# Forward transform of the next image moved into the convolution of the present one, its statistics read from a second load, rows stored in pair order

## The chip, the cores and the metric

One core of a Trainium2 chip runs the kernel. The metric is device time in microseconds (us). TensorE is PE in the profile and its weight loads PEld; VectorE is DVE, ScalarE is ACT, SyncE is SP. SP issues nearly every DMA.

## The reference, cut to what matters

Two layers act on a tensor of 8 images of 512 x 512 pixels with 16 channels, float32.

```python
M = dct_matrix(16)
# layer 0
Ahat = einsum('Ddc,kc->Ddk', weight, M)          # weight: 512 x 512 x 16
Xhat = einsum('Ndnc,kc->Ndnk', gn(x), M)
Chat = einsum('Ddk,Ndnk->NDnk', Ahat, Xhat)
x = x + einsum('NDnk,kc->NDnc', Chat, M)
# layer 1: 3 x 3 convolution, 16 channels to 16, padding SAME
x = x + conv(gn(x), filters) + bias
# gn: per image, 8 groups of 2 channels, mean and variance over all pixels, eps 1e-5
```

## The kernel before

A column of 8 pixels times 16 channels fills the 128 partitions, so an image of 512 columns is 64 groups (`NG`), numbered g, and a step on one group handles a 128 x 512 tile. The whole image lies in SBUF in the tile `image` (`Z`), one bank-wide slot of 2 KB a partition for each group. Products are done in two float16 parts (high and low) in three passes. The order of the work is written out by hand, engine by engine, with semaphores.

An introduction runs once. The first block loads the weights and finds scales. The second (lines 378 to 462) transforms the weights: for each g PE transposes four 128 x 128 pieces (L398), ACT copies (L426), PE multiplies by the transform (L408), ACT writes the high part to `stage` (L435), DVE the low part (L449, two instructions), and SP stores 256 KB to DRAM (`a_split`, L386). L435 and L449 write each row's place in pair order, through `paired` and `natural`, so even and odd rows come apart. After every eighth group SP loads one of eight 2 MB parts of image 0 into the freed slots (`load_natural`, L300), and DVE takes statistics of it (L241), eight instructions for each part.

Then `image` runs once per image, seven times as a loop and once alone, as one block with a barrier at its end. Its stages:

- F, the forward transform (L586 to L607). For each g: four transposes (L590), a centring copy out of PSUM to the ring `transposed` (`xt`, 8 slots) by ACT for even g (L711) and by DVE for odd g (L751), four float32 products with the scaled transform (L605), the high part by ACT (L717) and the low part by DVE (L757), both written over the group's slot of `image`. SP stores the centred tiles, two groups a DMA (`keep`, L481). Transposes run two groups ahead; transposes and products have four PSUM banks each.
- M, the channel products (L611 to L624). For each of 16 channels k: 48 matmuls of 128 x 512, evacuated by two copies each on ACT (L721, L722) and DVE (L761, L762) over the same slots. SP loads the weights of channel k, 1 MB in two DMAs, as soon as channel k-2 is finished (`load_a`, L473), into a ring of two.
- B, the inverse transform (L637 to L648), with the sum with x taken by DVE (L774) from tiles that SP brings back (`restage`, L488), and statistics of the sum (L768). A chain of small instructions (L796 to L848) turns them into scales.
- C, the convolution (L663 to L701). It has 17 regions of 32 columns with two halves each, so 34 steps, which this text numbers n. ACT normalises each group twice (L735, L738) and DVE makes the low part (L857, `split`), into the ring `arena` of 12 groups. PE runs 54 full-array matmuls (L682) and 27 pairs on half arrays (L691, L696) in a full step, into one of three pairs of banks (`PAIR_BANKS`), DVE writes the result (L886), and SP stores it (L554). When the next image exists, SP also loads it by 2 MB parts into slots of `image` that C has used up (L300), and DVE takes its statistics between the regions (L241). At the end follow the means, moments, variances and the scaled transform for the next image (L251 to L282), with two small matmuls (L286, L290) and one square root on ACT (L294).

What a reader should keep in mind of the order: an engine does its list in order, so all of a region's groups are split (`split_goal`) before the region's two results are written. The ring of 12 makes the split of group g wait for the steps that still read slot g - 12.

```python
# C on the vector engine, one region (L863 to L892)
split_to(split_goal(j))
x_stats_of(dve, tx, i, groups)        # 4 or 8 instructions, where due
for h in range(HALVES):
    dve.wait_ge(c_product, n + 1)
    # result of step n
```

Of the kernel before, what the change touches and what calls it, by code (L numbers as in the profile page):

```python
# [34 lines left out]
PAIR_BANKS = 3  # L35
# [3 lines left out]
REGION_LAG = TH // 2  # L39
HSLOTS = 12  # L40
# [66 lines left out]
def build(nc, x, weight, filters, bias, consts, out):  # L107
    ctx = ExitStack()
    with ctx:
# [22 lines left out]
        xt = sb("transposed", [P, XTS, BANK])  # L132
        con = sb("constants", [P, CONST_N])
# [19 lines left out]
        a_scale, a_unscale, x_negmean, bias_p = (cols(1) for _ in range(4))  # L153
# [21 lines left out]
        w_in = [sem(f"w_in{i}") for i in range(NG // 8)]  # L175
        a_in = [sem(f"a_in{i}") for i in range(2)]
# [15 lines left out]
        x_dve, x_pe, x_act = sem("x_dve"), sem("x_pe"), sem("x_act")  # L192
# [72 lines left out]
        def x_scales(dve, t):  # L265
# [16 lines left out]
            t.done(nc.vector.tensor_scalar(dct_r[:, :], cst["dct"], x_r, x_f, ALU.mult, ALU.mult))  # L282

# [94 lines left out]
        with nc.Block() as block:  # L378
# [35 lines left out]
            def paired(a):  # L414
                return a.rearrange("p (h r i) -> p h i r", h=HALVES, r=2)

            def natural(a):
                return a.rearrange("p (h i r) -> p h i r", h=HALVES, r=2)

            @block.scalar  # L420
            def _(act):
# [7 lines left out]
                for g in range(NG):  # L429
# [11 lines left out]
            def _(dve):  # L441
                t = Tally(x_dve)

                for g in range(NG):
                    dve.wait_ge(f_hi, g + 1)
                    low = None
                    for h in range(HALVES):
                        half = slice(h * 2 * P, (h + 1) * 2 * P)
                        low = nc.vector.scalar_tensor_tensor(  # L449
                            a_stage[:, g % AS, 1, half].rearrange("p (r i) -> p i r", r=2),  # L450
                            f_bank(g)[:, half].rearrange("p (i r) -> p i r", r=2), a_scale,
                            a_stage[:, g % AS, 0, half].rearrange("p (r i) -> p i r", r=2),
                            ALU.mult, ALU.subtract)
                    low.then_inc(f_lo, 1)
# [23 lines left out]
        def keep(sp, m):  # L478

            i = 2 * m % XTS  # L480
            sp.dma_start(t_dram[:, 2 * m:2 * m + 2, :, :].rearrange("p g r i -> p (g r i)"),  # L481
                         xt[:, i:i + 2, :].rearrange("p g w -> p (g w)")).then_inc(xt_kept[m % (XTS // 2)], 16)

# [10 lines left out]

        Y_EARLY = 3 * NG // 4
        Y_MEAN = NG + 4 + 1
        Y_MOMENT, Y_VARIANCE = Y_MEAN + 3, Y_MEAN + 7
        Y_SHIFT = Y_VARIANCE + 5

# [13 lines left out]
        RG = RW // TW  # L513

        def split_goal(j):

            return min(RG * (j + 1) + min(3 + RG * j, 2 * RG - 1), NG)


        LOAD_AT = {min(j for j in range(NG) if split_goal(j) >= 8 * (i + 1)): i for i in range(NG // 8)}  # L520
        NREG = W // RW + 1

        def image(b, following):

            with nc.Block() as block:
                @block.sync
                def _(sp):
                    load_a(sp, 0)
                    load_a(sp, 1)
                    for m in range(NG // 2):  # L530
                        sp.wait_ge(f_even, m + 1)
                        sp.wait_ge(f_odd, m + 1)
                        keep(sp, m)
                    for i in range(XTS // 2):
                        sp.wait_ge(xt_kept[i], 16 * (NG // XTS))
                    restage(sp, 0)
                    restage(sp, 1)
                    for k in range(2, C):
                        sp.wait_ge(m_product, k - 1)
                        load_a(sp, k)  # L540
                    for j in range(2, NB):
                        sp.wait_ge(b_sum, GB * (j - 1))
                        restage(sp, j)
                    for j, w0, w1, _ in regions():
                        if following is not None and j in LOAD_AT:
                            sp.wait_ge(c_lo, 8 * (LOAD_AT[j] + 1))
                            load_natural(sp, x[following], LOAD_AT[j], x_in)
                        for h in range(HALVES):
                            n = HALVES * j + h
                            sp.wait_ge(c_out, n + 1)  # L550
                            dst = out[b, 2 * P * h:2 * P * (h + 1), w0:w1, :]\
                                .rearrange("b (i r) w k -> i (b r) (w k)", r=2)
                            src = out_stage[:, n % STAGES, 0:2 * (w1 - w0) * C].rearrange("p (r w) -> p r w", r=2)
                            sp.dma_start(dst, src).then_inc(stored[n % STAGES], 16)  # L554
                    for r in range(STAGES):
                        sp.wait_ge(stored[r], 16 * len(range(r, HALVES * NREG, STAGES)))

                def wait_slot(eng, g, transposed, product):
                    eng.wait_ge(transposed, g + 1)
# [365 lines left out]
```

## Time and profile before

| | us |
|---|---|
| median of 3 runs | 4368.67 (4364.77 to 4379.13) |
| profiled execution, own time | 4364.45 |
| profiled execution, span | 4362.7 |
| PE busy | 3762.1 (86%) |
| PE weight loads busy | 2648.1 (61%) |
| DVE busy | 2532.3 (58%) |
| ACT busy | 1820.9 (42%) |
| DMA | 712.38 MB, 163 GB/s in the mean |

The span is what the profiler recorded from the first to the last instruction; the execution's own time is 1.75 us more. The granted clock of TensorE is 0.963 in the mean over the span, where 1 is 2.4 GHz and 0.5 is 1.2 GHz. Busy time counts records, and records of one engine can overlap. A row of the windows below has the stretch (us from the start of the span), its length, then busy us and count of records of PE, PEld, DVE, ACT and POOL, the granted clock, the mean busy share of the DMA engines, and GB/s. A row of a timeline has start, length, engine, line, operation, and in brackets the idle time before it with what ended it.

### The profile page before, as it was taken

Reading aid. Unit: us, or ns where it says so; the run is one execution under the profiler, and the core shown is the slowest. Engines: PE = TensorE matmul, PEld = TensorE weight load, DVE = VectorE, ACT = ScalarE, POOL = GpSimd, SP = SyncE. Lnnn points to the kernel's source line nnn. Section 1 sums busy time; section 2 is a strip of 40 time slices with the busy share of each in tenths; the row PEclk is TensorE's granted clock in tenths of the full one; section 3 lists DMA queues with packets and bytes.
Section 4 is the critical chain, followed back from the end, with each engine's and each line's share of the span. In section 5 each row is a group of like instructions: output and inputs, shape, how many; then the busy total and the mean of one; then the engine's idle time right before and its main releaser. Section 6 shows DMA issues by size and latency. Waiting matters only on the chain. (4 is left out here: it accounts for less than half of the span.)

```text
span 4362.7 us, 99987 instructions
## 1 busy us (share of the span) xinstructions
PE 3762.1 (86%) x43494; PEld 2648.1 (61%) x43494; DVE 2532.3 (58%) x3951; ACT 1820.9 (42%) x2706; POOL 0.2 (0%) x4
## 2 busy tenths in 40 slices
PE   2569988899779997799888997889977999789989
PEld 1256458844568456774478545884567845686459
DVE  5973188713786158741787227861478516873176
ACT  2963147412545136431374214550254413643147
POOL 0000000000000000000000000000000000000000
PEclk9989999999999999999999999999989999999999
DMA  7654268533675256742676436843467425764264
GB/s 191 180 189 153 85 135 263 205 126 101 160 235 204 102 122 188 233 162 97 135 224 215 136 94 150 260 187 115 113 168 238 181 106 127 203 224 154 79 136 158
DMA packets 598902, 712.38 MB, mean 163 GB/s; under 512 B 33040, under 2 KB 463120, under 8 KB 598416
## 3 DMA queue, kind: packets, MB, share of 16 engines
q1 hardware_dynamic: 595856, 705.38, 54.3%
q8 instruction: 358, 5.87, 0.6%
q14 instruction: 128, 1.05, 0.1%
q10 hardware_dynamic: 2560, 0.08, 0.0%
HBM read 420.14 MB, written 285.21 MB: 162 GB/s over the span
## 5 line engine op out<-in xcount | busy, mean ns | idle before, releaser
L620 PE MATMUL banks<-image,arena 128*128 128x512 f16 x6144 | 1327.5, 379 | 11.3 <-DVE image L757 11.3
L620 PEld LDWEIGHTS banks<-image,arena 128*128 128x128 f16 x6144 | 600.5, 98 | 735.8 <-DVE image L757 12.8
L761 DVE COPY image<-banks 128x512 f32<-128x512 f32 x128 | 88.5, 692 | 1173.6 <-PE banks L620 1173.6
L682 PE MATMUL banks<-taps_hi,arena 128*128 128x96 f16 (+2 forms) x9216 | 611.5, 205 | 85.0 <-DVE arena L857 41.1
L647 PE MATMUL banks<-transposed,idct_scaled 128*128 128x512 f32 x1024 | 532.2, 602 | 63.5 <-DVE image L774 59.2
L721 ACT ACTIVATE image<-banks 128x512 f32<-128x512 f32 x128 | 76.4, 597 | 1203.7 <-PE banks L620 1203.7
L682 PEld LDWEIGHTS banks<-taps_hi,arena 128*128 128x128 f16 x9216 | 517.6, 100 | 96.7 <-issue 53.3
L682 PE MATMUL banks<-taps_lo,arena 128*128 128x96 f16 (+2 forms) x4608 | 553.9, 204 | 18.6 <-issue 18.5
L605 PE MATMUL banks<-dct_scaled,transposed 128*128 128x128 f32 x4096 | 545.9, 277 | 0.0
L735 ACT ACTIVATE arena<-image,small 128x512 f16<-128x512 f32 x512 | 413.1, 807 | 240.1 <-PE banks L696 230.7
L605 PEld LDWEIGHTS banks<-dct_scaled,transposed 128*128 128x128 f32 x4096 | 504.1, 194 | 0.3
L728 ACT ACTIVATE transposed<-banks 128x512 f32<-128x512 f32 x512 | 304.0, 597 | 430.9 <-PE banks L633 430.9
L757 DVE TENSOR_TENSOR image<-banks,image 128x512 f16<-128x512 f32 x512 | 354.1, 692 | 178.0 <-ACT image L717 177.9
L774 DVE TENSOR_TENSOR image<-banks,stage 128x512 f32<-128x512 f32 x512 | 347.9, 680 | 153.3 <-DMA stage<-x_transposed 116.3
L857 DVE TENSOR_TENSOR arena<-image,arena 128x512 f16<-128x512 f32 x512 | 340.5, 691 | 141.3 <-ACT image L738 139.9
L633 PEld LDWEIGHTS banks<-constants,image 128*128 128x128 f32 x2048 | 255.2, 141 | 273.2 <-issue 255.0
L738 ACT ACTIVATE image<-image,small 128x512 f32<-128x512 f32 x512 | 410.2, 801 | 0.0
L717 ACT ACTIVATE image<-banks 128x512 f16<-128x512 f32 x512 | 305.7, 597 | 233.4 <-PE banks L605 233.4
L590 PE MATMUL banks<-constants,image 128*128 128x128 f32 x2048 | 317.1, 281 | 46.7 <-issue 40.5
L696 PE MATMUL banks<-taps_hi,arena 64*128 64x96 f16 (+2 forms) x4608 | 330.6, 200 | 29.7 <-issue 29.5
L691 PE MATMUL banks<-taps_hi,arena 64*128 64x96 f16 (+2 forms) x4608 | 329.8, 200 | 24.2 <-issue 24.2
L768 DVE BATCH_NORM_STATS2 y_stats<-image 128x6 f32<-128x512 f32 x512 | 349.1, 683 | 0.0
(101 smaller groups left out, 4596.8 us busy)
## 6 DMA issues: line engine op xcount, KB each, us to landing
image<-in_x SPq DMA_DIRECT2D x256, 512.0 KB, 7.0
arena<-a_split SPq DMA_DIRECT2D x256, 512.0 KB, 4.1
x_transposed<-transposed SPq DMA_DIRECT2D x256, 512.0 KB, 2.6
stage<-x_transposed SPq DMA_DIRECT2D x512, 256.0 KB, 5.0
out<-stage SPq DMA_DIRECT2D x240, 512.0 KB, 5.1
image<-in_L_conv_weight SPq DMA_DIRECT2D x32, 512.0 KB, 7.5
a_split<-stage SPq DMA_DIRECT2D x64, 256.0 KB, 2.9
out<-stage SPq DMA_DIRECT2D x16, 480.0 KB, 3.1
```

The costliest lines, as they stand in the source:

```text
L605: last = nc.tensor.matmul(ps[:, AHEAD + g % 4, c * P:(c + 1) * P], xt[:, g % XTS, rows], dct_r[:, :], start=True, stop=True)
L620: last = nc.tensor.matmul(bank, a_ring[:, k % 2, c, w_part, o * P:(o + 1) * P], Z16[:, :, c, x_part, k, :], start=(c == 0 and w_part == 0 ...
L647: nc.tensor.matmul(ps[:, AHEAD + g % 4, :], idct_s[:, :], xt[:, g % XTS, :], start=True, stop=True).then_inc(b_product, 1)
L682: nc.tensor.matmul(banks[r][:, at * C:(at + hi - lo) * C], h_ring[:, g % HSLOTS, s, u, at_row:at_row + P], t_part[:, r, lo * C:hi * C], st ...
L691: nc.tensor.matmul(banks[0][:, at * C:(at + hi - lo) * C], h_ring[lower, g % HSLOTS, s, u, at_row - 1:at_row - 1 + P], t_part[lower, 2, lo ...
L696: last = nc.tensor.matmul(banks[1][:, at * C:(at + hi - lo) * C], h_ring[upper, g % HSLOTS, s, u, at_row + 1:at_row + 1 + P], t_part[upper ...
L735: nc.scalar.activation(h_ring[:, g % HSLOTS, 0, :, 1:PAIRS + 1], Z[:, g, :].rearrange("p (u i) -> p u i", u=2), ACT.Identity, bias=h_shift ...
L738: nc.scalar.activation(Z[:, g, :], Z[:, g, :], ACT.Identity, bias=h_shift, scale=h_scale).then_inc(c_norm, 1)
L757: nc.vector.tensor_tensor(f_part(g, 1), f_out(g), f_part(g, 0), ALU.subtract).then_inc(f_lo, 1)
L768: t.done(nc.vector.bn_stats(ystat[:, g, :], Z[:, g, :]))
L774: nc.vector.tensor_tensor(Z[:, g, :], ps[:, AHEAD + g % 4, :], stage[:, j % 2, i, :], ALU.add)\
L857: nc.vector.tensor_tensor(h_ring[:, g % HSLOTS, 1, :, 1:PAIRS + 1], Z[:, g, :].rearrange("p (u i) -> p u i", u=2), h_ring[:, g % HSLOTS, 0 ...
```

## The change

It has five parts.

1. The rows of `image` are loaded in pair order (even rows of a half, then odd rows; `load_natural`), so `paired` and `natural` go away. L435 writes contiguously and L449 becomes one instruction of 128 x 512 in place of two of 128 x 256.
2. Statistics of the next image are taken in M, not in C: SP loads the image a second time, in eight units of 2 MB with 16 KB a partition (`load_unit`), alternately into `stage` and `transposed`, which are idle in M, and DVE takes eight statistics (`x_unit_stats`) after the copies of channels 1, 2, 4, 5, 7, 8, 10 and 11. The means follow on DVE after channel 15; moments and scales are computed in steps 2 and 4 of C.
3. The forward transform of image 0 gets a block of its own (`alone`), with its own barrier. For the next image it runs inside C (`beside`): from step 6 on, each step is followed by two groups, and step 33 by the last ten. Its transposes and its products have two banks each in place of four, and `PAIR_BANKS` is 2 in place of 3.
4. DVE's and ACT's splits are issued by step, two groups for each, not by region.
5. `keep` and the first two `load_a` of the next image are issued in C, the first two `restage` after M's last `load_a`.

```diff
-PAIR_BANKS = 3
+PAIR_BANKS = 2
+F_BANKS = 2 * PAIR_BANKS
+F_AT = 6
+F_EVERY = 2
+UNITS = NG // 8
...
+        def x_unit_stats(dve, t, i):
+            dve.wait_ge(stat_loaded[i % 2], 16 * (i // 2 + 1))
+            v = stat_in[i % 2].rearrange("p (n c) -> p n c", c=C)
+            for q in range(GROUPS):
+                t.done(nc.vector.bn_stats(xstat[:, q, i, :], v[:, :, GC * q:GC * q + GC]))
+
+        def load_unit(eng, src, i):
+            rows = src[:, H // UNITS * i:H // UNITS * (i + 1), :, :]
+            eng.dma_start(stat_in[i % 2], rows.rearrange("b d (e w) k -> (b d e) (w k)", e=2))\
+               .then_inc(stat_loaded[i % 2], 16)
...
-                part = src[:, c * P:(c + 1) * P, 2 * BW * i:2 * BW * (i + 1), :].rearrange("b p w k -> p (b w k)")
+                h, r = divmod(c, 2)
+                rows = src[:, 2 * P * h:2 * P * (h + 1), 2 * BW * i:2 * BW * (i + 1), :]
+                part = rows.rearrange("b (p r) w k -> r p (b w k)", r=2)[r]
...
-                    nc.scalar.activation(paired(a_stage[:, g % AS, 0, :]), natural(f_bank(g)), ACT.Copy,
-                                         scale=a_scale)\
+                    nc.scalar.activation(a_stage[:, g % AS, 0, :], f_bank(g), ACT.Copy, scale=a_scale)\
...
+            def on_pe(self, pe, g):
+                if g == 0:
+                    self.transpose(pe, 0)
+                    self.transpose(pe, 1)
+                if g + 2 < NG:
+                    self.transpose(pe, g + 2)
+                self.product(pe, g)
...
-            return min(RG * (j + 1) + min(3 + RG * j, 2 * RG - 1), NG)
+            return min(RG * (n // 2) + RG // 2 * (n % 2) + 2 * RG + 1, NG)
+
+        def forward_groups(n):
+
+            upto = NG if n == STEPS - 1 else min(max(F_EVERY * (n - F_AT + 1), 0), NG)
+            return range(min(max(F_EVERY * (n - F_AT), 0), NG), upto)
...
+                    if following is not None:
+                        sp.wait_ge(c_product, STEPS)
+                        load_a(sp, 0)
+                        load_a(sp, 1)
+                        while kept < NG // 2:
+                            keep(sp, kept)
+                            kept += 1
+                        all_kept(sp)
```

The order on PE before and now, at the end of a step in the middle of C. L682, L691 and L696 of before are L799, L808 and L813 now; the transposes are L590 before and L546 now, the products L605 and L556. Before:

```order
L691 MATMUL banks<-taps_hi,arena 128x48
L696 MATMUL banks<-taps_hi,arena 128x48
L682 MATMUL banks<-taps_hi,arena 128x48 x2
L682 MATMUL banks<-taps_lo,arena 128x48 x2
```

Now:

```order
L808 MATMUL banks<-taps_hi,arena 128x48
L813 MATMUL banks<-taps_hi,arena 128x48
L546 MATMUL banks<-constants,image 128x128 x4
L556 MATMUL banks<-dct_scaled,transposed 128x128 x4
L546 MATMUL banks<-constants,image 128x128 x4
L556 MATMUL banks<-dct_scaled,transposed 128x128 x4
L799 MATMUL banks<-taps_hi,arena 128x48 x2
L799 MATMUL banks<-taps_lo,arena 128x48 x2
```

Two groups of the forward transform, 16 matmuls in the list, now stand between one step's last pair and the next step's first matmul.

The order on DVE in the middle of C, one period. Before, a period is a region of two steps (L886 is the result, L857 the split, L241 the statistics):

```order
L886 SCALAR_TENSOR_TENSOR stage<-banks,small 128x1024 x2
L857 TENSOR_TENSOR arena<-image,arena 128x2x256 x4
L241 BN_STATS x_stats<-image 128x6 x4
```

Now a period is one step (L990 is the result, L972 the split, L586 the centring, L595 the low part), with the semaphores that each waits for:

```order
L972 TENSOR_TENSOR arena<-image,arena 128x2x256 [waits c_norm] x2
L990 SCALAR_TENSOR_TENSOR stage<-banks,small 128x1024 [waits stored0,c_product]
L595 TENSOR_TENSOR image<-banks,image 128x4x128 [waits f_hi]
L586 TENSOR_SCALAR transposed<-banks,small 128x512 [waits xt_kept3,f_product,f_transposed]
L595 TENSOR_TENSOR image<-banks,image 128x4x128 [waits f_hi]
```

The statistics have left C, and three instructions of the forward transform stand behind each result.

SP's list in the middle of C now, one step (L695 is the result's store, L491 `keep`); before, the row of L491 was not there, and each load of a 2 MB part, four DMAs, stands ahead of a step as it did:

```order
L322 ISA [waits c_lo]
L322 DMA image<-in_x 128x8x128
L695 ISA [waits c_out]
L695 DMA out<-stage 256x1x512
L491 DMA x_transposed<-transposed 128x1024 [waits f_odd,f_even]
```

Each step's store is now followed by one `keep`.

## Rows read from the trace of the kernel before

**Rows 1.** Windows: M, B, C, F, last C, introduction (two).

```profile
884.00:1050.00 166.00, 165.47 (x767) 74.83 (x765) 19.83 (x31) 16.77 (x32) 0.00 (x0) 1.00 0.31 102
1050.00:1144.00 94.00, 83.30 (x380) 48.82 (x381) 73.51 (x123) 38.59 (x66) 0.00 (x0) 1.00 0.77 157
...
1159.00:1298.00 139.00, 114.69 (x3456) 109.22 (x3456) 115.23 (x158) 88.50 (x124) 0.00 (x0) 0.97 0.78 237
...
1311.00:1400.00 89.00, 87.38 (x769) 87.09 (x770) 64.78 (x96) 57.01 (x96) 0.00 (x0) 0.98 0.54 214
4245.00:4357.00 112.00, 109.93 (x3449) 106.69 (x3446) 79.59 (x97) 87.99 (x123) 0.00 (x0) 0.98 0.40 148
...
76.00:262.00 186.00, 99.61 (x380) 51.39 (x379) 171.83 (x179) 183.41 (x130) 0.00 (x0) 0.98 0.62 167
262.00:283.00 21.00, 1.28 (x5) 1.12 (x6) 12.75 (x36) 0.20 (x1) 0.00 (x0) 0.50 0.46 121
```

**Rows 2.** Timelines of PE: first matmuls of M, C and the last M.

```profile
371.94 2.33 PE L620 MATMUL banks<-image,arena 128*128 128x512 f16 x10 [1.42 <-DVE image L757]
...
645.26 0.29 PE L682 MATMUL banks<-taps_hi,arena 128*128 128x80 f16 x2 [2.94 <-DVE arena L857]
...
3968.86 1.47 PE L620 MATMUL banks<-image,arena 128*128 128x512 f16 x6 [1.41 <-DVE image L757]
```

**Rows 3.** PE's waits in C, 1159 to 1298 us (us, times, longest).

```profile
PE banks L682 <- issue: 7.9, 8, 2.1
PE banks L691 <- issue: 7.1, 5, 2.5
PE banks L696 <- issue: 5.3, 6, 1.6
PE banks L682 <- DVE arena L857: 5.0, 2, 2.9
```

**Rows 4.** All of PE's waits in the last C, 4245 to 4357 us.

```profile
PE banks L682 <- DVE arena L857: 2.0, 1, 2.0
```

**Rows 5.** DMA queue of the instructions, same stretch (packets, MB, share).

```profile
q8 instruction: 27, 0.44, 1.3%
```

**Rows 6.** Timeline at the end of C: last DVE instruction, then F.

```profile
1306.18 0.34 DVE L282 TENSOR_SCALAR dct_scaled<-constants,small 128x128 f32<-128x128 f32 x1
1311.20 2.42 PEld L590 LDWEIGHTS banks<-constants,image 128*128 128x128 f32 x12 [6.62 <-issue]
```

**Rows 7.** Timeline of DVE at the end of the last C.

```profile
4349.83 1.28 DVE L886 SCALAR_TENSOR_TENSOR stage<-banks,small 128x1024 f32<-128x1024 f32 x1 [2.24 <-PE banks L696]
4353.17 1.28 DVE L886 SCALAR_TENSOR_TENSOR stage<-banks,small 128x1024 f32<-128x1024 f32 x1 [2.06 <-PE banks L696]
```

**Rows 8.** Timelines in C: a split on ACT, a region on DVE.

```profile
1181.14 0.80 ACT L735 ACTIVATE arena<-image,small 128x512 f16<-128x512 f32 x1
1181.85 0.80 ACT L738 ACTIVATE image<-image,small 128x512 f32<-128x512 f32 x1
...
1206.17 2.49 DVE L857 TENSOR_TENSOR arena<-image,arena 128x512 f16<-128x512 f32 x4
...
1210.96 2.46 DVE L886 SCALAR_TENSOR_TENSOR stage<-banks,small 128x1024 f32<-128x1024 f32 x2
```

**Rows 9.** The page: costliest groups, the low part of F.

```profile
L757 DVE TENSOR_TENSOR image<-banks,image 128x512 f16<-128x512 f32 x512 | 354.1, 692 | 178.0 <-ACT image L717 177.9
```

**Rows 10.** Timeline of SP in C: the issue of one load of 2 MB.

```profile
1181.39 5.64 SPq L300 DMA_DIRECT2D image<-in_x  x4
```

**Rows 11.** DMA issues in M (KB each, us to landing).

```profile
arena<-a_split SPq DMA_DIRECT2D x28, 512.0 KB, 4.0
```

**Rows 12.** Timeline in the introduction: two groups of the weights on DVE.

```profile
150.06 2.49 DVE L449 SCALAR_TENSOR_TENSOR stage<-banks,small,stage 128x256 f16<-128x256 f32 x2
...
152.89 2.49 DVE L449 SCALAR_TENSOR_TENSOR stage<-banks,small,stage 128x256 f16<-128x256 f32 x2
```

**Rows 13.** Timeline of DVE at the end of the introduction.

```profile
270.89 4.84 DVE L241 BATCH_NORM_STATS2 x_stats<-image 128x6 f32<-128x512 f32 x8 [5.40 <-DMA image<-in_x]
```

More of the change, by code:

```diff
@@ L175, in build @@
         w_in = [sem(f"w_in{i}") for i in range(NG // 8)]
+        stat_loaded = [sem(f"stat_loaded{i}") for i in range(2)]
         a_in = [sem(f"a_in{i}") for i in range(2)]
@@ L445, in _ @@
                     dve.wait_ge(f_hi, g + 1)
[L446 to L454, printed above, removed]
+                    nc.vector.scalar_tensor_tensor(a_stage[:, g % AS, 1, :], f_bank(g), a_scale,
+                                                   a_stage[:, g % AS, 0, :], ALU.mult, ALU.subtract).then_inc(f_lo, 1)
                     if g >= 12:
@@ new lines, in build, with _ @@
+        with nc.Block() as block:
+            alone = Forward(0, AHEAD, False)
+            @block.sync
+            def _(sp):
+                load_a(sp, 0)
+                load_a(sp, 1)
+                for m in range(NG // 2):
+                    keep(sp, m)
+                all_kept(sp)
+                for i in range(2):
+                    sp.wait_ge(a_in[i], A_LOADED)
+            @block.tensor
+            def _(pe):
+                for g in range(NG):
+                    alone.on_pe(pe, g)
+            @block.scalar
+            def _(act):
+                for g in range(NG):
+                    alone.on_act(act, g)
+            @block.vector
+            def _(dve):
+                for g in range(NG):
+                    alone.on_dve(dve, g)
@@ L540, in _ @@
                         load_a(sp, k)
+                        if following is not None and k - 2 in STAT_AT and STAT_AT[k - 2] + 2 < UNITS:
+                            sp.wait_ge(x_dve, GROUPS * (STAT_AT[k - 2] + 1))
+                            load_unit(sp, x[following], STAT_AT[k - 2] + 2)
+                    if following is not None:
+                        sp.wait_ge(x_dve, GROUPS * UNITS)
+                    restage(sp, 0)
+                    restage(sp, 1)
                     for j in range(2, NB):
@@ new lines, in _ @@
+                            store(n, w0, w1)
+                            if following is not None and n + 1 < STEPS:
+                                while 2 * kept + 1 < forward_groups(n).stop:
+                                    keep(sp, kept)
+                                    kept += 1
+                    if following is not None:
+                        sp.wait_ge(c_product, STEPS)
+                        load_a(sp, 0)
+                        load_a(sp, 1)
+                        while kept < NG // 2:
+                            keep(sp, kept)
+                            kept += 1
+                        all_kept(sp)
+                        for i in range(2):
+                            sp.wait_ge(a_in[i], A_LOADED * (C // 2))
@@ L722, in _ @@
                         nc.scalar.activation(*m_copy(k, 1), ACT.Copy).then_inc(m_act, 1)
-                    for i in range(XTS // 2):
-                        act.wait_ge(xt_kept[i], 16 * (NG // XTS))
+                    if following is not None:
+                        act.wait_ge(x_dve, GROUPS * UNITS)
                     for g in range(NG):
@@ L762, in _ @@
                         nc.vector.tensor_copy(*m_copy(k, 3)).then_inc(m_dve, 1)
+                        if following is not None and k in STAT_AT:
+                            x_unit_stats(dve, tx, STAT_AT[k])
+                    if following is not None:
+                        x_means(dve, tx)
                     t = Tally(y_dve)
@@ L863, in _ @@
-                    for j, w0, w1, _ in regions():
-                        split_to(split_goal(j))
-                        if following is not None:
-                            for back, groups in ((2, range(0, 4)), (3, range(4, 8))):
-                                i = LOAD_AT.get(j - back)
-                                if i is not None and i < NG // 8 - 1:
-                                    x_stats_of(dve, tx, i, groups)
-                            if j == NREG - 2:
-                                x_stats_of(dve, tx, NG // 8 - 1, range(0, 4))
-                            if j == NREG - 1:
-                                x_stats_of(dve, tx, NG // 8 - 1, range(4, 8))
-                                x_means(dve, tx)
+                    done = 0
```

262 lines of the change are left out of this document (146 added, 116 removed).

## The prediction

> **What bounds the kernel now.** I read the windows by stage first, since the page's mean over the span hides five stages of different kinds. From the first M to the last there are seven turns in 3968.86 - 371.94 us, 513.85 us each [rows 2]. From M's start to C's start takes 645.26 - 371.94 = 273.3 us [rows 2]; so from C's start to the next M's start 240.5 us are left, and that is the stretch the change rebuilds. It holds C, an end stretch in which PE hardly works, and F. In F and M PE is busy for nearly the whole window (87.4 of 89 us, 165.5 of 166 us) [rows 1]. C is different: with a next image it takes 139 us, without one 112 us [rows 1], for the same matmuls. PE's records fill 110 of the 112 us, so 112 us is about what PE needs alone.
>
> Where do the other 27 us of C go? The obvious answer is DVE, which has the statistics to take. The waits say otherwise: of PE's waits with a next image, 20.3 us are named "issue" (7.9 + 7.1 + 5.3), against 5.0 us for the split on DVE [rows 3]. The issue waits lie inside a step, between two matmuls that need nothing from another engine, and the last C has none of them [rows 4]. In the same stretch 27 packets of instructions come in by DMA [rows 5], and the DMA engines are busy at a share of 0.78, against 0.40 in the last C, which loads no image [rows 1]. I read it so: PE runs out of instructions while the 2 MB loads fill the DMA queues. About 0.75 us are lost per packet. That reading is an inference from the place of the gaps.
>
> The end stretch has DVE's last statistics, the chain of small instructions and the barrier: from the last of them, 1306.18 + 0.34 us, to F's first work at 1311.20 us go 4.7 us [rows 6]. Then F can't begin before C is over, although PE, DVE and ACT each have gaps in C.
>
> **The change, part by part.** The sum is against the profiled execution's own 4364.45 us, 4.2 us under the median of the three runs shown.
>
> C with F inside it. Work of PE: 112 us for C [rows 1], and F's 64 groups. F's window has 87.1 us of weight loads, which is 1.36 us a group [rows 1]. Together 112 + 87 = 199 us. Does another engine need longer? Take one step. PE: a full step of C is 3.34 us (4353.17 - 4349.83) [rows 7], two groups 2.7 us, so 6.0 us. ACT: two splits, each two instructions that start 0.71 us apart [rows 8], 2.8 us; and three instructions of F (one centring, two high parts) at no more than that, 2.1 us; in all 4.9 us. DVE: two splits at 2.49 / 4 us, one result at 2.46 / 2 us [rows 8], and three instructions of F at 0.69 us [rows 9]: 1.2 + 1.2 + 2.1 = 4.5 us. PE has the longest list, by 1.1 us.
>
> Do the waits in the lists let PE run? The order on each engine answers that. PE's product of group g needs the centring of g and the low part of g - 2, its transpose of g + 2 the centring of g; with two groups a step, all of these belong to the step before. The splits for a step of C are issued two steps ahead. DVE's result of step n needs C's step n and must come before step n + 2. So ACT and DVE may be most of a step late without holding PE. I take no loss here, and for the start-up of the first group at step 6, where transpose, centring and product have nothing ahead of them, 1 us. Two pairs of banks in place of three: the result has one step of PE in which to be written, 3.3 us, and takes 1.2 us [rows 7, 8], behind at most two splits (2 x 1.4 us by ACT's pace). Nothing, at most 5 us in steps 0 to 5, where F doesn't yet stretch a step.
>
> The end: after PE's last product come the high and low parts, 1.4 us, as M's wait shows now [rows 2], and the barrier with the loop's jump, 4.7 us [rows 6]. `load_a` is issued when the last step of C is done, and lands in 4 us [rows 11], while the last ten groups take 13.6 us. So 6 us.
>
> Issue waits: between nothing and 20.3 us [rows 3], or more (a rival below). I take 6 us, nearer to nothing. Two of eight loads fall into steps 0 to 5, which are C alone as now: 2/8 of 20.3 is 5 us. For the rest, a full step has 81 matmul places or some 200 instructions with their weight loads in 3.34 us, and now 2.7 us of F with few instructions follow each; the longest gap is 2.5 us [rows 3], and F's 2.7 us cover that.
>
> Sum of the stretch: 199 + 1 + 6 + 6 = 212 us, against 240.5 us: 28.5 us less, seven times 200 us less. Of the DMA: C takes 0.78 x 139 = 108 us of all 16 engines and F 0.54 x 89 = 48 us [rows 1], so 156 us of 212; the load for F's group 8i is issued five steps, or 30 us, before its transpose. SP needs 5.6 us to issue a load's four DMAs [rows 10]; with four stores and four `keep` at the same 1.4 us each, four steps have 17 of 24 us. Hidden, but if the sum of transfers grew by a third it would bind.
>
> M. DVE gets eight units of eight statistics, at 0.6 us each [rows 13], 4.8 us behind the copies of a channel; a channel lasts 166 / 16 = 10.4 us, and DVE is busy 19.8 of 166 us [rows 1]. Hidden by PE's matmuls. SP and the DMA get 16.8 MB more in a stage where their share is 0.31 [rows 1]. How fast a unit of 16 KB pieces goes no row shows: F's `keep` reaches 214 / 0.54 = 396 GB/s, `restage` with 1 KB pieces only 157 / 0.77 = 204 GB/s [rows 1]. At 396 a unit takes 5.3 us, at 204 10.3 us. In three channels (31 us) fall two units and three `load_a` of at most 4 us [rows 11]: 22.6 us or 32.6 us. I take the first, as the pieces are nearest to those of `keep`: no cost; the other end is a rival. The means come on DVE while PE transposes for B. B, its chain and the first `restage`, now issued about two channels ahead of B: nothing.
>
> Introduction. L435 and L449 lose their scattered writes. Now a group starts every 2.83 us (152.89 - 150.06), of which DVE's two low parts are 2.49 us [rows 12]. With contiguous writes ACT has two instructions at some 0.7 us [rows 8], DVE 0.69 + 0.6 us [rows 9, 13], and PE keeps its 99.6 / 64 = 1.6 us [rows 1]. The transfers then bind: 0.62 x 186 + 0.46 x 21 = 125 us of all engines [rows 1]. From the block's start at 76 us, and 4 us for the first group, this ends at 205 us; with 6 us for gaps at 211 us, and then, as now, 12 us from the last part's arrival at 270.89 us to F's start at 283 us [rows 13]. So 223 us in place of 283 us: 60 us less. Bounds: 30 us less if the DMA reaches a share of only 0.8, 80 us less if PE's 100 us were all.
>
> F of image 0 alone gains a barrier: M's wait of 1.4 us [rows 2] becomes 6 us, so 5 us more. Its F has the same PE work. The last C has no F: no change.
>
> **Sum:** 4364.5 - 200 - 60 + 5 = 4109 us for an execution like the profiled one; four more for the median, 4113 us.
>
> **A rule against the row.** As shown, PE waited 20.3 us for issue in a C with loads, and none in the last C [rows 3, 4]. The Trainium skill (Runtime: NRT & Kernel Launch, Instruction fetch mechanics) says that fetching is hidden because the sequencer dispatches more slowly than the buffer fills. By that rule my 6 us would be nothing, and the sum 42 us lower. The trace disagrees.
>
> **Rivals.**
> 1. The issue waits stay whole. For it: DMA's share is 156 / 212 = 0.74 over all of the stretch, nearly the 0.78 that C has now, so a packet of instructions mostly meets a full queue. Against it: F's pauses. Then 20 us, not 6, a turn: 7 x 14 = 98 us more, 4211 us. Chance 0.16.
> 2. Units are slow in M. At 10.3 us each the two first ones delay `load_a` of channel 2 to 20.6 + 4 us against 20.8 us, and every three channels lose 1.6 us: 4 + 8 = 12 us a turn, 84 us, 4197 us. For it, `restage`'s rate; against, `keep`'s. Chance 0.08.
> 3. Slower than before: each instruction packet waits for the transfers ahead of it. C with F has some 27 packets for C [rows 5] and 5 for F. It decides from where the gap a packet is over 1.3 us: (200 + 60 - 5) / 7 = 36 us a turn, and 6 + 36 = 42 us by 32 packets is 1.3 us, against 0.75 us in the rows. At 1.5 us: 48 us, 4113 + 7 x 42 = 4407 us. For it, `keep` and the store now follow each other all the time; against it, the last C, with stores alone, has no such wait. The Trainium skill (DMA: Bandwidth & Descriptors, Queues, rings and completion order) says that each engine alternates between its rings by whole packets, so an instruction fetch would wait for one packet of SP's ring; this case's rows have only the sum. Chance 0.03.
> 4. C and F lose to each other what they gained, by small waits in each step: 28 x 1.3 us, within 0.3% of before. Chance 0.02.
>
> **How the numbers follow.** A measurement of this kernel tells 0.3% from no change. Forecast 0.71, with a range of its own from 4060 us (no issue wait, introduction at 70 us less) to 4170 us (12 us of issue waits and bank waits, introduction at 45). The range of 8 in 10 reaches to rivals 1 and 2: 4060 to 4215 us. Faster 0.95, same 0.02, slower 0.03.
>
> **What would show it.** From C's start to M's start 212 us; per step 6.0 us; PE busy over 90% there; PE's issue waits 6 us a turn, in steps 0 to 5; M and B as long as now; the second block of the introduction some 60 us shorter with a DMA share over 0.9. I am wrong if PE waits in each step for a centring or a low part, if M's window grows, or if issue waits fill the new stretch.

## The result, and the profile after

The changed kernel takes 4165.05 us in the median of four runs (4150.81 to 4169.27), the kernel before 4369.07 us in the runs beside it: a ratio of 0.952, 95% interval 0.950 to 0.955. That is 204 us less, where 256 us less was forecast. The profiled execution took 4167.9 us, its span is 4166.1 us.

Windows of the changed kernel, which answer to [rows 1]: the introduction in two rows, the first stretch of a later M, C with F inside it, its steady part, and the last C.

```profile
core 0: us, PE busy (x) PEld busy (x) DVE busy (x) ACT busy (x) POOL busy (x), PEclk, DMA share, GB/s
75.00:190.00 115.00, 91.61 (x384) 53.27 (x384) 77.69 (x120) 78.56 (x130) 0.00 (x0) 0.92 0.95 278
190.00:205.00 15.00, 1.09 (x4) 1.00 (x4) 7.90 (x23) 0.00 (x0) 0.00 (x0) 0.50 0.44 114
794.50:808.00 13.50, 13.50 (x50) 5.57 (x51) 0.09 (x1) 0.09 (x1) 0.00 (x0) 0.79 0.79 314
1073.00:1279.00 206.00, 196.26 (x4212) 192.25 (x4211) 145.97 (x205) 144.03 (x215) 0.00 (x0) 0.98 0.77 251
1109.00:1267.00 158.00, 158.00 (x3381) 155.65 (x3380) 115.30 (x153) 111.88 (x169) 0.00 (x0) 1.00 0.78 259
4044.00:4162.00 118.00, 112.25 (x3456) 108.62 (x3456) 82.86 (x101) 88.77 (x124) 0.00 (x0) 0.96 0.38 141
```

The fifth row is the heart of it: for 158 us, from the first group of F to the end of step 32, PE is busy for 158.00 us, with the DMA engines at 0.78. Interleaving leaves PE no gap there. The step's length shows in the timeline of DVE: two results one step apart.

```profile
1151.25 1.28 DVE L990 SCALAR_TENSOR_TENSOR stage<-banks,small 128x1024 f32<-128x1024 f32 x1
...
1157.29 1.28 DVE L990 SCALAR_TENSOR_TENSOR stage<-banks,small 128x1024 f32<-128x1024 f32 x1
```

They stand 6.04 us apart, as forecast (6.0 us). What is lost lies at the two ends. PE's waits from that C's start (1072.90 us) to the start of M (1291.32 us), which answer to [rows 3]:

```profile
PE banks L737 <- issue: 6.8, 1, 6.8
PE banks L556 <- DVE image L595: 4.9, 1, 4.9
PE banks L808 <- issue: 3.2, 2, 2.0
PE banks L799 <- DVE stage L990: 3.1, 1, 3.1
PE banks L799 <- DVE arena L972: 2.9, 1, 2.9
PE banks L546 <- ACT transposed L571: 0.5, 1, 0.5
PE banks L546 <- issue: 0.2, 1, 0.2
```

The first row is the gap between F's last product and M. The second is one wait of 4.9 us near the end of F. The third are the issue waits, 3.4 us with the last row's, where the kernel before had 20.3 us [rows 3]; both of the 3.2 us fall at 1096 and 1102 us, ahead of step 6. The fourth is a wait for a free pair of banks 11 us after C's start. The fifth, for the first split, ends where C begins, and is as long as it was before [rows 2]. The kernel before had its second wait for a split, 2.0 us [rows 4], where the wait for banks is now.

Where the second wait comes from shows in the timelines of SP, PE and ACT at the end of the stretch:

```profile
1267.89 2.03 SPq L481 DMA_DIRECT2D arena<-a_split  x4
...
1270.03 12.04 SPq L491 DMA_DIRECT2D x_transposed<-transposed  x5
...
1279.12 0.69 ACT L571 ACTIVATE transposed<-banks,small 128x512 f32<-128x512 f32 x1 [4.92 <-DMA x_transposed<-transposed]
...
1281.16 3.37 PE L556 MATMUL banks<-dct_scaled,transposed 128*128 128x128 f32 x16 [4.94 <-DVE image L595]
```

ACT wants to centre group 62 into the ring slot of group 54. The `keep` of groups 54 and 55 stands in SP's list behind the four DMAs of the two `load_a`, which wait for C's last step; it is issued at 1270 us, and its landing is behind their 2 MB. ACT names that DMA. PE waits for DVE in name, and DVE waits for ACT.

Starts of M and C in the profiled executions (first matmul of each) give the turns:

| mean over seven turns, us | before | forecast | changed kernel |
|---|---|---|---|
| C's start to next M's start | 239.3 | 212 | 218.5 |
| M's start to C's start | 274.5 | as before | 277.3 |
| a turn | 513.85 | 485.4 | 495.7 |
| first M's start (introduction and F of image 0) | 371.9 | 317 | 298.9 |

M itself, a part of the second row, takes 165.6 us before and 167.0 to 168.5 us after. The forecast's 240.5 us for the first row came from the first turn alone; the mean of the seven is 239.3 us.

### The profile page after: what moved, and what is told of

It reads as the page before. It is cut to its first block and busy times, and to the rows that moved or that the text cites. A ratio compares the mean times of both kernels' runs of the same rounds, so it can differ in the third digit from the quotient of the medians.

```text
span 4166.1 us, 100592 instructions
## 1 busy us (share of the span) xinstructions
PE 3757.6 (90%) x43494; PEld 2648.8 (64%) x43494; DVE 2454.8 (59%) x3895; ACT 1726.4 (41%) x2706; POOL 0.2 (0%) x4
## 5 line engine op out<-in xcount | busy, mean ns | idle before, releaser
L737 PE MATMUL banks<-image,arena 128*128 128x512 f16 x6144 | 1346.7, 383 | 44.0 <-issue 38.1
L799 PE MATMUL banks<-taps_hi,arena 128*128 128x96 f16 (+2 forms) x9216 | 606.6, 205 | 46.2 <-DVE arena L972 23.6
L556 PE MATMUL banks<-dct_scaled,transposed 128*128 128x128 f32 x4096 | 552.8, 279 | 34.5 <-DVE image L595 34.5
L799 PEld LDWEIGHTS banks<-taps_hi,arena 128*128 128x128 f16 x9216 | 535.6, 100 | 54.0 <-issue 46.5
L799 PE MATMUL banks<-taps_lo,arena 128*128 128x96 f16 (+2 forms) x4608 | 553.1, 205 | 0.0
L556 PEld LDWEIGHTS banks<-dct_scaled,transposed 128*128 128x128 f32 x4096 | 509.0, 196 | 35.7 <-issue 35.7
L972 DVE TENSOR_TENSOR arena<-image,arena 128x512 f16<-128x512 f32 x512 | 353.9, 694 | 287.0 <-ACT image L854 286.5
L595 DVE TENSOR_TENSOR image<-banks,image 128x512 f16<-128x512 f32 x512 | 354.2, 692 | 134.5 <-ACT image L580 133.5
L990 DVE SCALAR_TENSOR_TENSOR stage<-banks,small 128x1024 f32<-128x1024 f32 (+2 forms) x304 | 334.9, 1111 | 81.5 <-PE banks L813 81.3
L808 PE MATMUL banks<-taps_hi,arena 64*128 64x96 f16 (+2 forms) x4608 | 322.1, 200 | 19.2 <-issue 19.2
L546 PE MATMUL banks<-constants,image 128*128 128x128 f32 x2048 | 319.3, 279 | 9.8 <-ACT transposed L571 3.4
```

Of the source, the lines that this page charges most:

```text
L556: last = nc.tensor.matmul(self.p_bank(g)[:, c * P:(c + 1) * P], xt[:, g % XTS, rows], dct_r[:, :], start=True, stop=True)
L595: nc.vector.tensor_tensor(f_part(g, 1), self.p_bank(g).rearrange("p (c w) -> p c w", c=CHUNKS), f_part(g, 0), ALU.subtract).then_inc(f_lo, 1)
L737: last = nc.tensor.matmul(bank, a_ring[:, k % 2, c, w_part, o * P:(o + 1) * P], Z16[:, :, c, x_part, k, :], start=(c == 0 and w_part == 0 ...
L799: nc.tensor.matmul(banks[r][:, at * C:(at + hi - lo) * C], h_ring[:, g % HSLOTS, s, u, at_row:at_row + P], t_part[:, r, lo * C:hi * C], st ...
L808: nc.tensor.matmul(banks[0][:, at * C:(at + hi - lo) * C], h_ring[lower, g % HSLOTS, s, u, at_row - 1:at_row - 1 + P], t_part[lower, 2, lo ...
L972: nc.vector.tensor_tensor(h_ring[:, g % HSLOTS, 1, :, 1:PAIRS + 1], Z[:, g, :].rearrange("p (u i) -> p u i", u=2), h_ring[:, g % HSLOTS, 0 ...
```

## The experiments

"C to M" below is the mean time from C's start to the next M's start, the first row of the table.

**Is it the loads or DVE that made C long before?** Two edits of the kernel before.

before_noload leaves out the next image's loads in C, and with them DVE's waits for their landing (images 1 to 7 are computed from what is left in the tile):

```diff
-                        if following is not None and j in LOAD_AT:
-                            sp.wait_ge(c_lo, 8 * (LOAD_AT[j] + 1))
-                            load_natural(sp, x[following], LOAD_AT[j], x_in)
...
```

> The kernel before without the loads of the next image in C (every image computes on what is left in the tile; the statistics are still taken, of that). Theory: PE's 20 us of issue waits in C come from the loads filling the DMA queues, so they vanish, and C is then bound by DVE with its statistics, about 7.3 us a region, 118 to 120 us in place of 139: some 130 us less, 4240 us. Rival: DVE with the statistics is what makes C long and the issue waits are only how it shows. Then C stays near 139 us and the kernel at 4365 us.

Measured 4265.1 us, ratio 0.976 (0.974 to 0.978), C to M 225.0 us. PE's waits in a C:

```profile
PE banks L588 <- issue: 6.9, 1, 6.9
PE banks L680 <- DVE stage L884: 5.6, 7, 2.8
...
PE banks L689 <- issue: 1.4, 2, 0.9
...
PE banks L694 <- issue: 0.3, 1, 0.3
```

L588 is F's first transpose after the barrier. Inside this C 1.7 us of issue waits are left, where the kernel before has 17.6 us in the mean of its seven (14.6 to 20.3 us; the forecast took the largest). PE now waits for DVE's results a little, seven times. C takes 122.6 us in the mean in place of 136.8 us, but not the 118 to 120 us that I expected of DVE, so 103 us came back, not 130.

The trace of the kernel before also shows what ends these waits. The profile counts the packets of the DMA queue of the instructions, 16 KB each ([rows 5] has 27 of them). All 119 issue waits in its eight C end 1.1 to 1.7 us after such a packet has landed, though only 11% of C's matmuls start in that interval. The longest:

```profile
1260.41 0.23 PE L691 MATMUL banks<-taps_lo,arena 64*128 64x96 f16 x1 [2.49 <-issue]
```

Its packet moved from 1257.89 to 1258.97 us. In f_at_end, below, the same holds for 110 of 110 issue waits in C (1.2 to 1.7 us). So PE waits there for its instructions, as the prediction had inferred.

before_nostats keeps the loads and leaves out the statistics in C: each is replaced by a write of one value, so images 1 to 7 are computed with other statistics.

```diff
-                t.done(nc.vector.bn_stats(xstat[:, q, i, :], v[:, :, GC * q:GC * q + GC]))
+                t.done(nc.vector.bn_stats(xstat[:, q, i, :], v[:, :, GC * q:GC * q + GC]) if real else
+                       nc.vector.memset(xstat[:, q, i, 1:2], 0.0))
...
```

> The kernel before with its loads in C, but each statistics instruction in C replaced by a write of one value a partition (so the statistics of images 1 to 7 are wrong). Theory: the issue waits come from the loads, so PE still has some 20 us of them and C is about 132 to 135 us; with the end stretch shorter by 2 to 5 us the kernel is at 4300 to 4340 us. Rival: DVE's 38 us of statistics are what made C long. Then C is 112 us as in the last image, and the kernel about 190 us faster, 4180 us.

Measured 4351.0 us, ratio 0.996 (0.995 to 0.998), C to M 237.0 us. The issue waits stay, 17.7 us in this C, 16.2 us in the mean:

```profile
PE banks L683 <- issue: 6.4, 7, 2.4
PE banks L692 <- issue: 6.0, 4, 1.8
PE banks L697 <- issue: 5.3, 6, 1.2
...
PE banks L287 <- DVE small L254: 2.9, 1, 2.9
```

So the loads caused the issue waits, and taking DVE's statistics out was worth 17 us, less than the 30 to 70 that I expected. None of it is in C, which stays at 136.8 us in the mean: the last row is PE's wait behind C for DVE's means, 2.9 us in place of 5.3 us, and 2.4 us seven times are the 17 us.

**What the interleaving does about them.** f_at_end runs the changed kernel with all of F after the last step of C:

```diff
-F_AT = 6
+F_AT = 33
```

> The changed kernel with all 64 groups of the next image's forward transform after step 33 in place of two groups a step from step 6 on. PE's work is the same, in another order. Theory: C without F's pauses and with the loads has its issue waits again, 16 to 20 us a turn in place of 3 to 4: 4255 to 4285 us. Rival: the issue waits had to do with something else that the change removed, and what counts is that the end stretch is gone; then PE does the same work as long, 4165 us, at most 20 us more.

Measured 4270.5 us, ratio 0.977 (0.976 to 0.979), C to M 233.5 us, in the expected range. PE's waits in one C:

```profile
PE banks L799 <- issue: 7.0, 6, 2.0
PE banks L808 <- issue: 6.6, 5, 1.6
PE banks L813 <- issue: 6.6, 5, 2.3
PE banks L799 <- DVE stage L990: 4.0, 2, 3.0
```

20.2 us of issue waits are back, 19.0 us in the mean against 3.2 us in the changed kernel. The same instructions with the same transfers, of which the `keep` now stand behind C, cost 105 us more when C runs as one piece. The price of the issue waits is even a little higher, since the wait of 4.9 us at the end of F has shrunk to 1.0 us or less here. Of the 204 us that the change brings, about half is thus the cover that F gives to PE's supply of instructions.

**Pair order alone.** before_pair has part 1 of the change in the kernel before (the diff is cut to the load and the high part):

```diff
-                    nc.scalar.activation(paired(a_stage[:, g % AS, 0, :]), natural(f_bank(g)), ACT.Copy,
-                                         scale=a_scale)\
+                    nc.scalar.activation(a_stage[:, g % AS, 0, :], f_bank(g), ACT.Copy, scale=a_scale)\
...
-                part = src[:, c * P:(c + 1) * P, 2 * BW * i:2 * BW * (i + 1), :].rearrange("b p w k -> p (b w k)")
+                h, r = divmod(c, 2)
+                rows = src[:, 2 * P * h:2 * P * (h + 1), 2 * BW * i:2 * BW * (i + 1), :]
+                part = rows.rearrange("b (p r) w k -> r p (b w k)", r=2)[r]
...
```

> The kernel before with part 1 of the change alone: rows in pair order, contiguous writes in the introduction. Theory: the introduction ends at 208 to 210 us in place of 283 us as in the changed kernel, the stages of the images stay as they are because PE bounds F: 4369 - 73 = 4296 us. Rival: part of the 73 us belongs to the separate block of the first forward transform, and pair order alone gives the 60 us that I had predicted or less: 4309 us or more. A second rival: contiguous centring copies also shorten F, then less than 4290 us.

Measured 4290.5 us, ratio 0.982 (0.980 to 0.984). The first M starts at 295.6 us, 76.4 us earlier than before, and a turn stays at 513.6 us, so all of the introduction's gain is pair order's. The changed kernel starts the first M at 298.9 us: its block for F alone costs 3.3 us.

**The wait at the end.** keep_first issues one `keep` ahead of `load_a`:

```diff
+                        while kept < NG // 2 - 4:
+                            keep(sp, kept)
+                            kept += 1
                         load_a(sp, 0)
                         load_a(sp, 1)
```

> The changed kernel with one keep (groups 54 and 55) issued before the two load_a at the end of C. Theory: in the changed kernel PE loses 4.4 to 5.7 us a turn at the product of the last groups, because the centring of group 62 needs the ring slot of group 54, whose keep stands behind both load_a on SP and in the queue. Then that wait goes, the turn is about 5 us shorter, and the kernel about 35 us faster than the changed one: 4130 us, ratio to before 0.945. Rival: the wait belongs to the two-bank forward transform running without the convolution as cover, whatever the order of the transfers. Then it stays, and so does 4165 us.

Measured 4139.8 us, ratio 0.948 (0.946 to 0.950), C to M 215.7 us. The wait is down to 0.4 us, but only 25 us of 35 came: the gap before M grew. PE's waits, and windows shortly ahead of M, which starts at 1283.12 us:

```profile
PE banks L740 <- issue: 10.7, 1, 10.7
...
PE banks L556 <- DVE image L595: 0.4, 2, 0.2
```

```profile
1265.00:1270.00 5.00, 4.82 (x44) 4.66 (x43) 3.72 (x7) 3.23 (x7) 0.00 (x0) 1.00 0.99 330
1270.00:1275.00 5.00, 2.19 (x16) 1.84 (x16) 2.50 (x4) 1.59 (x3) 0.00 (x0) 1.00 1.00 379
1275.00:1280.00 5.00, 0.00 (x0) 0.00 (x0) 0.00 (x0) 0.00 (x0) 0.00 (x0) 0.54 0.31 127
```

PE is done at 1272.4 us, the DMA engines at a share of 0.99 to 1.00 are not until about 1276 us. The barrier stands behind their landing. So the block's end is now bound by transfers, which the `keep` wait had hidden. one_load adds to keep_first that the second `load_a`, with the wait for it, moves to the start of M (cut to the issue):

```diff
                         load_a(sp, 0)
-                        load_a(sp, 1)
...
                 def _(sp):
+                    load_a(sp, 1)
                     if following is not None:
                         load_unit(sp, x[following], 0)
```

> The changed kernel with the keep of groups 54 and 55 ahead of load_a, and the second load_a moved to the start of M, where its weights are needed 10 us later. Theory: with the first edit alone the wait for the keep went, but the gap between PE's last product and M grew from 6.8 to 10.7 us, because after C's last step 2 MB of load_a and four or five keeps (4.5 MB at some 350 GB/s, 13 us) keep the DMA engines at a share of 1.0 and all must land before the barrier. One MB less in that queue brings the gap back to 6 to 7 us: a turn of 213 us from C's start to M's start in place of 218.5, 4125 to 4130 us. Rival: the gap comes from the barrier and the jump, not from transfers; then the turn stays at 215.4 us and the kernel at 4140 us.

Measured 4124.8 us, ratio 0.944 (0.942 to 0.945), C to M 213.3 us, as expected. The gap is 8.0 us in the same turn, not quite the 6 to 7 us.

**The wait for banks.** tuned adds one line to one_load:

```diff
-            return min(RG * (n // 2) + RG // 2 * (n % 2) + 2 * RG + 1, NG)
+            return 2 * RG - 1 if n == 0 else min(RG * (n // 2) + RG // 2 * (n % 2) + 2 * RG + 1, NG)
```

> As one_load, and only 7 groups (as in the kernel before) split ahead of the first result in C in place of 9. Theory: PE waits 2.2 to 3.4 us at the third step for a free pair of banks, because the first result stands behind nine splits at ACT's 1.4 us each; two splits fewer take most of that away: 1.5 to 2.5 us for each of eight images, 12 to 20 us less than one_load. Rival: the wait moves on to the next step, since the same splits are then due before the second result: no difference to one_load.

Measured 4102.3 us, ratio 0.938 (0.937 to 0.940): 22.5 us less than one_load, a little more than expected, C to M 210.2 us. This version beats both kernels. PE's waits near the start of C hardly shrink. In the turn shown one_load has one of 2.4 us for banks; here PE waits 2.0 us for banks, and 0.7 us for a split (the second row without the 2.9 us ahead of C):

```profile
PE banks L738 <- issue: 7.7, 1, 7.7
PE banks L800 <- DVE arena L973: 3.6, 2, 2.9
PE banks L546 <- issue: 3.0, 1, 3.0
PE banks L800 <- DVE stage L991: 2.0, 2, 1.6
```

What changes is the granted clock behind them. Windows from 10 us after C's start, of one_load and of this kernel:

```profile
1072.56:1077.56 5.00, 3.64 (x66) 3.61 (x68) 4.45 (x8) 5.00 (x8) 0.00 (x0) 0.71 1.07 288
...
1072.89:1077.89 5.00, 3.36 (x112) 3.21 (x109) 3.32 (x6) 5.00 (x8) 0.00 (x0) 1.00 0.99 286
```

In one_load the clock is at 1.2 GHz for 3.4 us behind the one wait of 2.2 to 3.1 us, in each of the eight C, which is 1.7 us of work at full speed. Here the wait is split into shorter ones, at most 1.6 us long, and the clock stays at 2.4 GHz in this place in all eight. That makes 14 of the 22.5 us; over the eight C the waits for banks and splits are 3 us shorter, and the issue waits in C and F 6 us. So the expected gain came, but most of it by another way than the wait's length.

before_banks2 asks what the third pair of banks is worth in the kernel before (`PAIR_BANKS = 2`):

> The kernel before with two pairs of banks in place of three in C. Theory: the price of the third pair is paid at the start of C only, 1 to 4 us an image, 10 to 30 us in all: 4380 to 4400 us. Rival: with a region's four splits ahead of its two results, DVE writes the first result of each region later than one step, and every region waits: 5 us and more an image times eight and growing, 4420 us or more. A second rival: nothing, 4368 us.

Measured 4459.8 us, ratio 1.021 (1.019 to 1.022), C to M 249.9 us: the rival, and not the price at the start of C alone that I expected. In one C:

```profile
PE banks L682 <- DVE stage L886: 21.6, 9, 3.6
```

before_steps2 has two pairs, and DVE's splits by step:

```diff
-                        split_to(split_goal(j))
...
                         for h in range(HALVES):
                             n = HALVES * j + h
+                            split_to(min(RG * (n // 2) + RG // 2 * (n % 2) + 2 * RG + 1, NG))
```

> The kernel before with two pairs of banks, as before_banks2, and DVE's splits issued by step as in the changed kernel (nine ahead of the first result, then two a step); the statistics stay at each region's start. Theory: in before_banks2 PE waited 20 us a C for a free pair because a region's four splits stand ahead of its two results; by step only two do, so most of the 87 us comes back and 4385 to 4410 us are left, the rest being the wait at the start of C and the statistics, which still come once a region. Rival: two pairs of banks are too few whatever the order, as long as C has nothing of F between its steps: 4440 us or more.

Measured 4408.0 us, ratio 1.009 (1.007 to 1.010). PE's wait for results in the same C is 8.3 us in place of 21.6 us, and 52 of the 87 us came back (against its own runs of before 38 us are left), as expected. So with two pairs the order of part 4 is worth 52 us, and even so two pairs are not free where F does not lie between the steps.

**Is M longer because of the second load?** no_units leaves out the second load and replaces its statistics by writes of one value:

```diff
-            dve.wait_ge(stat_loaded[i % 2], 16 * (i // 2 + 1))
...
-                t.done(nc.vector.bn_stats(xstat[:, q, i, :], v[:, :, GC * q:GC * q + GC]))
+                t.done(nc.vector.memset(xstat[:, q, i, 1:2], 0.0))
...
-                            load_unit(sp, x[following], STAT_AT[k - 2] + 2)
```

> The changed kernel without the second load, and each of its statistics in M replaced by a write of one value (so the statistics of images 1 to 7 are wrong). Theory: M takes 167 to 168.5 us in place of 165.6 because its first matmuls run at half the granted clock after the idle end of the block, and the units have no part in it: 4160 to 4165 us, the same within 0.3%. Rival: the loads delay the weights of the first channels, or DVE's statistics delay its copies; then M goes back to 165.6 us and the kernel to 4145 us.

Measured 4154.1 us, ratio 0.951 (0.949 to 0.953), against 0.952 for the changed kernel: the intervals overlap. The time lies between the 4160 to 4165 us of my theory and the rival's 4145 us, so it decides nothing; M does. M takes 167.0 to 168.3 us here, against 167.0 to 168.5 us with the units and 165.6 us before. So it is longer without them too. The units may still cost up to some 10 us in all, which these runs can't tell from nothing.

## Why the prediction was right or wrong

The time lies in the stated range and in the forecast's own range, near its upper end. Its terms:

- **PE's work in the stretch, 199 us: right.** From C's start to F's last product at 1284.5 us are 211.6 us, and 11.9 us of these are waits (all rows of PE's waits above but the first and the fifth, which lie outside): 199.7 us. Two errors cancel in it: the 112 us of C held a wait of 2.0 us [rows 4], and at the lower clock PE now loses some 2 us more than there.
- **A step of 6.0 us, no waits inside it: right.** 6.04 us, PE busy 158.00 of 158 us. The lists of ACT and DVE, taken as 4.9 and 4.5 us, were busy 4.3 and 4.4 us a step, and had the room that their order needs.
- **Issue waits: the mechanism was right, the size 6 us was too high.** 3.4 us in the turn shown, all ahead of step 7. That the loads cause them and that PE waits for packets of instructions was an inference; before_noload shows the first, and the landings of the packets, ahead of each such wait's end, the second. How the loads delay a packet stays open. By the Trainium skill's rule (Runtime: NRT & Kernel Launch, Instruction fetch mechanics), that fetching is hidden, f_at_end would have run near the changed kernel's time. It took 105 us more, so the trace disagrees with the rule.
- **The end, 6 us: this step failed.** "`load_a` is issued when the last step of C is done, and lands in 4 us, while the last ten groups take 13.6 us" took it by itself. I had listed `keep` as hidden by its share of the DMA, and had not followed the ring: group 62 needs the slot of group 54, whose `keep` comes after `load_a` in SP's list. That cost 4.9 us a turn (4.4 to 5.7), some 34 us in all. Behind it lay a second limit, some 4.5 MB of `load_a` and `keep` that must land before the barrier. The gap itself was 6.8 us for 6.
- **Two pairs of banks, nothing to 5 us, taken as nothing: the size was off.** PE waited 2.2 to 3.1 us for banks in each of the eight C, where I had placed the risk, because nine splits stand ahead of the first result in place of seven. In the kernel before a wait of 2.0 to 2.7 us for a split stood there, so the wait itself grew little. But behind the new one the granted clock falls to 1.2 GHz for 3.4 us in all eight C, before in three of eight:

```profile
1082.90:1087.90 5.00, 3.64 (x66) 3.63 (x68) 4.45 (x8) 5.00 (x8) 0.00 (x0) 0.66 1.09 283
```

The last C grew from 112.6 to 117.5 us. That can't be put to the banks alone: it took 116.0 and 116.1 us in before_nostats and before_noload, where it is the last C of the kernel before, with the fall of the clock and 1.4 to 1.5 us of issue waits. So the 112 us on which the forecast stands were those of a lucky execution.
- **M as long as before: missed, by 1.4 to 2.9 us.** The reason that I had considered (slow units, rival 2) isn't it: a unit lands in 8 us, and M stays as long without units. In the first 13.5 us of the M shown the granted clock is 0.79 in the mean and 50 matmuls run, against 1.00 and 63 or 64 matmuls in the same stretch before; 13 or 14 matmuls at 0.2 us are the 2.8 us. The clock falls in the idle gap at the block's end, as it did before, but then F's first groups bore it. In the profiled execution of one_load the clock was not low in the first M, and this M took 165.5 us:

```profile
298.03:311.53 13.50, 13.50 (x63) 6.13 (x64) 1.39 (x3) 1.09 (x2) 0.00 (x0) 1.00 0.92 362
```

- **The introduction, 60 us: too little, 76 us by before_pair.** That the transfers would bind is right: share 0.95 in the window. But all of them took 0.95 x 115 + 0.44 x 15 = 116 us of the engines, not the 125 us that I had from the old share, and of the 6 us that I had added for gaps nothing came: the last part arrived at 196 us, where I had 211 us.
- **The barrier of F alone, 5 us:** 3.3 us.

The sum: 4109 us for an execution like the profiled one; measured 4167.9 us. The first M started 18 us earlier than forecast, the seven turns took 10.4 us more each, 73 us in all, and the last image some 3 us more: -18 + 73 + 3 = 58, against a difference of 59 us; 1 us is rounding in the forecast's sum. So part of the nearness is luck: the introduction's gain hid 18 of the 76 us that the images took beyond the forecast.

Of the rivals, the first (issue waits stay whole, 4211 us) did not occur, and the second's price didn't occur either. The third, each packet of instructions waiting longer than before, is refuted by the 158 us without a gap.

## What to carry to other kernels

Before a stage is laid into another, follow each ring of buffers through the queue that frees it, in the order of issue: a transfer that is cheap in its share can still stand behind 2 MB that wait for something else. A wait that is named "issue" inside a run of independent matmuls, only where other transfers fill the queues, can be worth more than an engine's whole list: here the statistics that kept DVE busy for 38 us of each C were worth 17 us in all, and none of it in C, while what covered the issue waits was worth 105. Such a wait can be told by setting its end beside the landings of the instruction queue's packets. The number of buffers between two engines can't be judged without the order of the consumer's list.

## What was not expected of the hardware

- Rearranged writes were worth 76 us in 64 groups: the high part on ACT took 2.7 us with its scattered target and 0.69 us without, and set the pace together with DVE's two low parts at 2.83 us a group [rows 12]; with contiguous writes the groups followed at 1.25 us until the transfers held them.
- The granted clock's fall to 1.2 GHz costs what runs behind the idle gap: 1.4 to 2.9 us of M here, as where 50 matmuls ran in 13.5 us in place of 63. A wait need not be long for it: in the changed kernel it fell behind waits of 2.2 to 3.1 us in all eight C, while in tuned it fell in none of them behind waits of up to 1.6 us.
- In keep_first, in the last 10 us that the transfers took at the end of the block, the DMA engines moved 330 to 379 GB/s at a share of 0.99 to 1.00, in 4 KB pieces, somewhat under the 396 GB/s estimated from F's share.
